# Products on TensorE ahead of two layer-norm waits in a two-layer decoder kernel

## The chip, the cores and the metric

The kernel runs on one NeuronCore of a Trainium2 chip. The metric is the device time of one execution in microseconds, the median of three runs. TensorE's clock is granted at one of two levels, 1.2 or 2.4 GHz; the profile gives it as a share of full speed, so 0.50 is half clock and 1.00 full clock.

## What is computed

A decoder of two post-norm layers runs over 32 sequences of 128 tokens with width 128. Each layer adds three sublayers to the stream, with a layer norm behind each. The first layer is what the change touches:

```python
x = _layernorm(x + _L0_attn_ref(x, ...))          # causal self-attention, 16 heads, alibi
x = _layernorm(x + _L0_xattn_ref(x, ctx, ctx, ...))  # cross-attention on 77 keys
x = _layernorm(x + _L0_ffn_ref(x, ...))           # 8 experts, top 2
x = _layernorm(x + _L1_attn_ref(x, ...))          # linear attention
x = _layernorm(x + _L1_xattn_ref(ctx, ctx, x, ...))  # sampled attention, 5 places per head
x = _layernorm(x + _L1_ffn_ref(x, ...))           # squared-relu MLP into a spiking unit
```

The layer norm is `(x - mean) / sqrt(var + 1e-5)` over the 128 channels of a token.

## The kernel before

The 32 sequences go in eight groups of B = 4, so a group is four tiles of 128 tokens by 128 channels. A group passes two halves: `first` is layer 0 (self-attention, cross-attention, experts), `second` is layer 1. While a group is in its second half, the next one is in its first. Each engine has its own program, and the order of steps on each engine is written out by hand: `schedule` lists the steps of the first half, and the table `BEHIND` says after which of them an engine puts which step of the second half. Engines meet at semaphores only.

The steps of the first half on TensorE are `xT0`, `prep1`, 22 steps `("a1", i)` of self-attention, `kv2` (keys and values of the cross-attention, from the context), `xT1`, `prep2` (its queries), 22 steps `("a2", i)`, `xT2`, `gates`, and 18 steps `("m", i)` of the experts. Each attention has 16 chunks of four heads: TensorE makes scores S from masked keys KM (L498), VectorE takes maxima and subtracts (L1016 to L1023), ScalarE takes the exponential (L738), TensorE transposes (L542), ScalarE copies out (L727), and TensorE multiplies with the values VM (L498). GpSimd builds the masked keys (L881).

The two places of the change are the steps `xT1` and `xT2`. There TensorE waits for the layer norm behind an attention and then transposes its result. The layer norm is a chain over two engines: the last product of the attention, y of sequence 3, then on VectorE the addition (L1045), four BN_STATS (L985), four BN_AGGR (L989), on GpSimd the addition and the power -0.5 (L871, L873), on VectorE the subtraction and the multiplication (L997, L998), then four transpositions on TensorE (L503), and ScalarE's copy to xT (L727).

```python
elif step == "xT1":
    pe.wait_ge(ln_ready.sem, ln_ready.at(g, 1))
    transpose_x(g, 1, xs)
```

From the second group on, steps of the second half stand around these places. The steps `("head", h)` on TensorE are the gathers of the sampled attention: 60 products of 80x32 bf16 each, `ps<-tab,hit` in the profile. VectorE prepares each one's operand (`hit`, L1292) and weighs its result (L1201), GpSimd adds (L934). One gather follows the transpositions of `xT1`, one follows `prep2`, two follow `("a2", 1)`; one stands ahead of `xT2` and one behind it.

A float32 product appears in the profile as two MATMUL records with two LDWEIGHTS; a transposition or a bf16 product appears as one. A PSUM bank holds 512 float32 columns. The products ("xT", 1) and ("xT", 2) go to bank 0, which the attention's scores of even chunks use before them.

Of the kernel before, what the change touches and what calls it, by code (L numbers as in the profile page):

```python
# [15 lines left out]
D = 128  # L16
# [188 lines left out]
def decoder(nc, a, out):  # L205
    NB = a["x"].shape[0]
    G = NB // B
    with ExitStack() as ctx:
        def sb(name, shape, dt=F32):
            return ctx.enter_context(nc.sbuf_tensor(name, shape, dt))  # L210
# [11 lines left out]
        def turn(g, name, n):  # L222
            k, before = banks.place[name]
            return g[0] * banks.turns[k] + (g[1] * banks.turns[k] + before + n)

        def bank_free(g, name):

            return turn(g, name, 1)
# [5 lines left out]
        def product_read(g, name):  # L234

            return turn(g, name, 2)

        def wr(name):

            return banks.written[banks.bank(name)]  # L240

        def em(name):

            return banks.emptied[banks.bank(name)]

        def ap(name):

            return ps[:, banks.bank(name), :]
# [18 lines left out]
        def packed(pack, rows=P):  # L267

            whole = sb(pack, [rows, sum(n for _, n in PACKS[pack])])
            at, arrays = 0, {}  # L270
            for name, n in PACKS[pack]:
                arrays[name] = whole[:, at:at + n]
                at += n
            return whole, arrays

        early, e_ = packed("early")
        ident, w1_qkv, w1_o = e_["ident"], e_["w1_qkv"], e_["w1_o"]
# [35 lines left out]
        xT = sb("xT", [D, T])  # L313
# [182 lines left out]
        def _(pe):  # L496
            def mm(o, lhsT, rhs, start=True, stop=True):
                return pe.matmul(o, lhsT, rhs, start=start, stop=stop)  # L498

            def transpose_x(g, s, src):  # L500
                pe.wait_ge(em(("xT", s)), bank_free(g, ("xT", s)))
                for b in range(B):
                    m = pe.transpose(ap(("xT", s))[:, b * P:(b + 1) * P], src[:, b, :], ident[:, :])  # L503
                m.then_inc(wr(("xT", s)), 1)

            def project(g, name, w, x):

                pe.wait_ge(em(name), bank_free(g, name))
                mm(ap(name)[:, 0:x.shape[-1] if len(x.shape) == 2 else x.shape[1] * x.shape[2]], w, x)\
                    .then_inc(wr(name), 1)  # L510

            def project_rows(g, name, w, x, n, m=P):

                pe.wait_ge(em(name), bank_free(g, name))
                for b in range(B):
                    last = mm(ap(name)[0:m, b * P:b * P + n], x(b), w)
                last.then_inc(wr(name), 1)

            def cols(t):
                return lambda b: t[:, b * P:(b + 1) * P]  # L520

            def attention(g, s, i):
# [22 lines left out]
                if 5 <= i < NCHUNK + 5:  # L545
# [10 lines left out]
                    if c == NCH - 1:  # L556
                        m.then_inc(wr(name), 1)

            def first(g, step):
                if step == ("a1", 0) and g is START:  # L560
                    pe.wait_ge(zeroed, NZ)
                if step == "kv2" and g is START:
                    pe.wait_ge(w2_loaded, 16 * NLOAD[1])
                if step == "xT0":
                    pe.wait_ge(x_loaded.sem, x_loaded.at(g, 16))
                    transpose_x(g, 0, xin)
                elif step == "prep1":
                    pe.wait_ge(em(("xT", 0)), product_read(g, ("xT", 0)))
                    project(g, "k1T", w1_qkv[:, D:2 * D], xT[:, :])
                    project(g, "q1T", w1_qkv[:, 0:D], xT[:, :])  # L570
                    project_rows(g, "v1", w1_qkv[:, 2 * D:3 * D], cols(xT), D)
                    pe.wait_ge(c_loaded.sem, c_loaded.at(g, 16))
                    pe.wait_ge(em("cT"), bank_free(g, "cT"))
                    for b in range(B):
                        m = pe.transpose(ap("cT")[:, b * P:b * P + NKEY], ctxin[:, b, :], ident[0:NKEY, 0:NKEY])
                    m.then_inc(wr("cT"), 1)
                elif step == "kv2":
                    project(g, "k2T", w2_k[:, :], cT[:, :, 1:1 + NKEY])
                    project_rows(g, "v2", w2_v[:, :], lambda b: cT[:, b, 1:1 + NKP], D, NKP)
                elif step == "xT1":  # L580
                    pe.wait_ge(ln_ready.sem, ln_ready.at(g, 1))
                    transpose_x(g, 1, xs)
                elif step == "prep2":
                    pe.wait_ge(em(("xT", 1)), product_read(g, ("xT", 1)))
                    project(g, "q2T", w2_q[:, :], xT[:, :])
                    pe.wait_ge(em("q2T"), product_read(g, "q2T"))
                elif step == "xT2":
                    pe.wait_ge(ln_ready.sem, ln_ready.at(g, 2))
                    transpose_x(g, 2, xs)
                elif step == "gates":  # L590
                    pe.wait_ge(em(("xT", 2)), product_read(g, ("xT", 2)))
                    project_rows(g, "gate", w3_gate[:, :], cols(xT), P)
                elif step[0] in ("a1", "a2"):
                    if step == ("a1", 0):
                        pe.wait_ge(em("q1T"), product_read(g, "q1T"))
                    attention(g, 1 if step[0] == "a1" else 2, step[1])
                elif step[0] == "tab":

                    p = step[1]
                    pe.wait_ge(em(("tab", p)), bank_free(g, ("tab", p)))  # L600
                    for j in range(2):
                        m = mm(ap(("tab", p))[0:NKP, j * 2 * D:(j + 1) * 2 * D], cT[:, 2 * p + j, 0:NKP], w5_kv[:, :])
                    m.then_inc(wr(("tab", p)), 1)
                elif step[0] == "m" and step[1] % 2 == 0 and step[1] < 2 * NE:
                    e = step[1] // 2
                    for c in range(NF):
                        name = ("h", e * NF + c)
                        pe.wait_ge(em(name), bank_free(g, name))
                        mm(ap(name), w3_fc[:, e, c * P:(c + 1) * P], xT[:, :]).then_inc(wr(name), 1)
                elif step[0] == "m" and step[1] % 2 == 1 and step[1] >= 3:  # L610
                    e = step[1] // 2 - 1
                    pe.wait_ge(em(("expert", e)), bank_free(g, ("expert", e)))
                    hidden = ("h", e * NF + NF - 1)
                    pe.wait_ge(em(hidden), product_read(g, hidden))
                    for b in range(B):
                        for c in range(NF):
                            m = mm(ap(("expert", e))[:, b * P:(b + 1) * P], hT[:, e % 2, c, b * P:(b + 1) * P],
                                   w3_proj[:, e, c, :], start=(c == 0), stop=(c == NF - 1))
                    m.then_inc(wr(("expert", e)), 1)
# [99 lines left out]

            pe.wait_ge(w_loaded, 16 * NLOAD[0])  # L720
            run(pe, "pe", first, second)

        @block.scalar
# [665 lines left out]
```

## Time and profile before

| what | value |
|---|---|
| time, median of 3 runs | 1776.39 us (1776.16 to 1777.23) |
| time of the profiled execution | 1774.85 us |
| its span | 1773.2 us |
| PE, DVE, ACT, POOL busy | 87%, 73%, 39%, 37% of the span |
| mean granted TensorE clock | 0.904 of full speed |

Engines: PE is TensorE's matrix multiplications, PEld its weight loads, DVE VectorE, ACT ScalarE, POOL GpSimd. A row of the timeline has the start in us, the length in us, the engine, the line in the kernel, the operation, out<-in, and the number of merged instructions; behind it in brackets the idle time of the engine ahead of it and what ended it.

### The profile page before, as it was taken

How to read it: one execution, taken by the hardware profiler on the slowest of the kernel's cores; microseconds unless marked ns; L12 is line 12 of the kernel's file. 1: busy time of each engine (PE TensorE's matmuls, PEld its weight loads, DVE VectorE, ACT ScalarE, POOL GpSimd, SP SyncE). 2: the span in 40 equal slices, each digit the busy share in tenths (PEclk: the TensorE clock that was granted, in tenths of full speed). 3: DMA queues.
4: the chain of work that ended last, by engine and by line, in shares of the span. 5: the costliest groups of instructions: out<-in, count | busy, mean ns of one | idle time of the engine just before them, and what ended most of it. 6: DMA issues, size and time to landing. Idle time of an engine off the chain costs nothing.

```text
span 1773.2 us, 38032 instructions
## 1 busy us (share of the span) xinstructions
PE 1541.8 (87%) x15424; PEld 1195.1 (67%) x15424; DVE 1302.6 (73%) x2856; ACT 684.2 (39%) x1381; POOL 652.3 (37%) x914
## 2 busy tenths in 40 slices
PE   6779979899889989899898998899898998989463
PEld 4556768667776668676686766866777766867352
DVE  4542779768786788867798597867888677985495
ACT  3443434435234343434343352353534343442100
POOL 8410743218420455207432083303552065320150
PEclk9889989999789998899898997899978998989656
DMA  6000022000310013100220003100031002200040
GB/s 212 1 1 21 1 77 77 13 16 1 100 54 12 16 29 93 34 12 16 68 67 25 22 1 96 58 12 16 4 111 40 12 16 59 76 20 18 27 126 6
DMA packets 28323, 73.85 MB, mean 42 GB/s; under 512 B 3288, under 2 KB 14584, under 8 KB 27768
## 3 DMA queue, kind: packets, MB, share of 16 engines
q1 hardware_dynamic: 28152, 71.42, 13.5%
q8 instruction: 125, 2.05, 0.5%
q14 instruction: 46, 0.38, 0.1%
HBM read 64.73 MB, written 2.75 MB: 38 GB/s over the span
## 4 chain that ended last, share of the span: by engine, by line
PE 63%; DVE 22%; issue 6%; ACT 5%; POOL 4%; DMA 1%; POOLq 0%; SPq 0%; DVEq 0%; ACTq 0%
PE ps L498 56%; PE ps L542 5%; DVE Pq L1016 3%; DVE mx L1019 2%; PE ps L503 2%; DVE stats L985 2%; DVE hit L1292 1%; DVE scratch L1268 1%; DVE xs L997 1%; POOL rs_x L873 1%; DVE xs L998 1%; DVE xs L1001 1%; DVE rden L1030 1%; POOL Pq L908 1%; POOL KM L881 1%
## 5 line engine op out<-in xcount | busy, mean ns | idle before, releaser
L498 PE MATMUL ps<-pt,VM 96*128 96x128 f32 (+1 forms) x2048 | 270.1, 276 | 2.0 <-issue 2.0
L934 POOL TENSOR_TENSOR scratch<-scratch 128x160 f32<-128x160 f32 x256 | 159.5, 641 | 286.9 <-DVE scratch L1201 285.5
L498 PEld LDWEIGHTS ps<-tab,hit 80*128 80x128 bf16 x7680 | 216.1, 100 | 64.2 <-DVE hit L1292 24.2
L498 PE MATMUL ps<-KM,qT 128*128 128x308 f32 (+1 forms) x512 | 244.2, 569 | 11.3 <-ACT cT L727 6.5
L498 PEld LDWEIGHTS ps<-w_proj,hT 128*128 128x128 f32 x2048 | 236.9, 192 | 23.4 <-issue 23.4
L498 PEld LDWEIGHTS ps<-pt,VM 96*128 96x128 f32 (+1 forms) x2048 | 248.2, 192 | 4.8 <-issue 1.9
L498 PE MATMUL ps<-tab,hit 80*128 80x32 bf16 x7680 | 219.1, 182 | 35.0 <-DVE hit L1292 21.4
L881 POOL TENSOR_TENSOR KM<-kT,early 128x512 f32<-128x512 f32 (+1 forms) x256 | 230.6, 910 | 44.0 <-PE ps L498 37.8
L498 PE MATMUL ps<-xT,w_fc 128*128 128x512 f32 x512 | 239.4, 608 | 6.0 <-ACT hT L789 6.0
L789 ACT ACTIVATE hT<-ps 128x512 f32<-128x512 f32 x256 | 152.1, 597 | 237.2 <-PE ps L498 237.1
L498 PE MATMUL ps<-w_proj,hT 128*128 128x128 f32 x2048 | 237.7, 275 | 0.0
L727 ACT COPY pt<-ps 128x512 f32<-128x512 f32 (+1 forms) x256 | 148.5, 580 | 177.0 <-PE ps L542 176.6
L738 ACT ACTIVATE Pq<-Pq 128x512 f32<-128x512 f32 (+1 forms) x256 | 140.3, 548 | 189.1 <-POOL Pq L908 107.6
L542 PEld LDWEIGHTS ps<-early,Pq 128*77 128x77 f32 (+1 forms) x1024 | 124.0, 146 | 102.3 <-issue 52.3
L542 PE MATMUL ps<-early,Pq 128*77 128x128 f32 (+1 forms) x1024 | 159.1, 279 | 18.5 <-ACT yo L727 17.0
L871 POOL TENSOR_TENSOR vare_y<-mv_y,power 128x4 f32<-128x4 f32 x24 | 4.8, 202 | 430.9 <-DVE mv_y L989 430.9
L498 PEld LDWEIGHTS ps<-xT,w_fc 128*128 128x128 f32 x512 | 82.9, 190 | 116.6 <-ACT hT L789 84.1
L1124 DVE SCALAR_TENSOR_TENSOR xb<-ps,gw,xb 128x128 f32<-128x128 f32 x224 | 63.1, 345 | 114.9 <-PE ps L498 114.7
L908 POOL TENSOR_TENSOR Pq<-Pq,mx 128x512 f32<-128x512 f32 x128 | 134.2, 1049 | 36.1 <-DVE mx L1019 36.1
L1292 DVE TENSOR_SCALAR hit<-hit,keys 80x2560 bf16<-80x2560 bf16 x128 | 132.3, 1034 | 11.2 <-DMA hit<-u_rows 10.5
L1201 DVE TENSOR_TENSOR scratch<-ps,w 128x320 f32<-128x320 f32 x256 | 114.8, 480 | 24.2 <-PE ps L498 23.9
L727 ACT COPY xT<-ps 128x512 f32<-128x512 f32 x48 | 28.1, 586 | 228.9 <-PE ps L503 228.9
(159 smaller groups left out, 2091.8 us busy)
## 6 DMA issues: line engine op xcount, KB each, us to landing
hit<-u_rows SPq DMA_DIRECT2D x128, 400.0 KB, 3.6
tab<-tab SPq DMA_DIRECT2D x8, 480.0 KB, 3.8
xin<-in_x_dram SPq DMA_DIRECT2D x8, 256.0 KB, 3.3
w_fc<-in_L_ffn_fc_w_dram SPq DMA_DIRECT2D x1, 2048.0 KB, 17.8
out_dram<-xs SPq DMA_DIRECT2D x16, 128.0 KB, 1.9
late<-in_late_dram SPq DMA_DIRECT2D x1, 1453.0 KB, 11.1
ctxin<-in_ctx_dram SPq DMA_DIRECT2D x8, 154.0 KB
hT<-in_mask_BxS_if_dram SPq DMA_DIRECT2D x1, 1232.0 KB, 13.1
```

The lines of the kernel that those rows point to most:

```text
L498: return pe.matmul(o, lhsT, rhs, start=start, stop=stop)
L542: m = pe.transpose(ap(("PT", s, k))[0:nk, n * P:(n + 1) * P], Pq[:, k % 4, n, 0:nk], ident[:, :])
L727: act.copy(dst, ap(name) if src is None else src).then_inc(em(name), 1)
L738: act.activation(Pq[:, k % 4, :, 0:nk], Pq[:, k % 4, :, 0:nk], ACT.Exp).then_inc(probs.sem, 1)
L789: act.activation(hT[:, e % 2, c, :], ap(name), ACT.Gelu).then_inc(em(name), 1)
L881: pool.tensor_tensor(KM[:, i % 4, :, 0:nk], spread_rows(kT[:, b * nk:(b + 1) * nk], HC), headmask[:, c * HC:(c + 1) * HC].unsqueeze(2).bro ...
L908: pool.tensor_tensor(Pq[:, k % 4, :, :], Pq[:, k % 4, :, :], mx[:, k % 4, :].unsqueeze(2).broadcast_to([P, HC, P]), ALU.subtract)\
L934: pool.tensor_tensor(kvs[:, h % HH, 2 * p:2 * p + 2, :, :].rearrange("q b n e -> q (b n) e"), gwt[:, k % 4, :, :, 0, :].rearrange("q b n e ...
L1016: dve.tensor_tensor(Pq[:, k % 4, :, :], src, bias1[:, c * HC:(c + 1) * HC, :], ALU.add)\
L1124: m = dve.scalar_tensor_tensor(out=ys[:, b, :], in0=ap(name)[:, b * P:(b + 1) * P], scalar=gw[:, b, e:e + 1], in1=(ys if e else xs)[:, b, ...
L1201: dve.tensor_tensor(gwt[:, k % 4, :, :, :, :].rearrange("q t n s e -> q t (n s) e"), src, bc(w, 2 * E), ALU.mult).then_inc(em(name), 1)
L1292: dve.tensor_scalar(rows, rows, keyrow[0:NR, 0:1], None, ALU.is_equal)\
```

## The change

A new helper `unread` waits until the bank of the named product is free and then multiplies the 128x128 identity with the 128x384 weights `w1_qkv`, n times, into the first 384 columns of that bank. Nothing reads these columns: the transpositions that follow overwrite the bank. It is called with n = 4 ahead of the wait of `xT1` and of `xT2`, once per group each, so 64 products in all. No semaphore is incremented.

```diff
+            def unread(g, name, n):
+
+                pe.wait_ge(em(name), bank_free(g, name))
+                for _ in range(n):
+                    mm(ap(name)[:, 0:3 * D], ident[:, :], w1_qkv[:, :])
+
@@
                 elif step == "xT1":
+                    unread(g, ("xT", 1), 4)
                     pe.wait_ge(ln_ready.sem, ln_ready.at(g, 1))
                     transpose_x(g, 1, xs)
@@
                 elif step == "xT2":
+                    unread(g, ("xT", 2), 4)
                     pe.wait_ge(ln_ready.sem, ln_ready.at(g, 2))
                     transpose_x(g, 2, xs)
```

TensorE's instructions around `xT1` of the second group, as changed (x4 counts float32 products, of two records each). `early` holds the identity and `w1_qkv`, `late` the other weights, `cT` the context, `xs` the normalized stream:

```order
L693 MATMUL ps<-early,scratch 80x128 x4
L498 MATMUL ps<-early,oT 128x128
L498 MATMUL ps<-cT,late 128x308
L498 MATMUL ps<-late,cT 96x128 x4
L498 MATMUL ps<-early 128x384 x4
L503 MATMUL ps<-early,xs 128x128 x4
L498 MATMUL ps<-tab,hit 128x32 x60
L498 MATMUL ps<-xT,late 128x512
L498 MATMUL ps<-tab,hit 128x32 x60
```

The row `ps<-early 128x384 x4` is new; it stands between the values of `kv2` and the transpositions, and the rest is as it was.

And TensorE's instructions around `xT2` of the same group, as changed:

```order
L498 MATMUL ps<-tab,hit 128x32 x120
L498 MATMUL ps<-late,oT 128x128
L498 MATMUL ps<-tab,hit 128x32 x60
L498 MATMUL ps<-early 128x384 x4
L503 MATMUL ps<-early,xs 128x128 x4
L498 MATMUL ps<-tab,hit 128x32 x60
L498 MATMUL ps<-w_gate,xT 128x128 x4
L498 MATMUL ps<-late,cT 96x256 x2
L498 MATMUL ps<-tab,hit 128x32 x60
```

Here the new row stands behind the gather that follows the last y, and ahead of the transpositions.

## Rows read from the trace of the kernel before

**Rows 1.** The page: busy time, TensorE's clock over 40 slices, the ending chain

```profile
PE 1541.8 (87%) x15424; PEld 1195.1 (67%) x15424; DVE 1302.6 (73%) x2856; ACT 684.2 (39%) x1381; POOL 652.3 (37%) x914
...
PEclk9889989999789998899898997899978998989656
...
PE 63%; DVE 22%; issue 6%; ACT 5%; POOL 4%; DMA 1%; POOLq 0%; SPq 0%; DVEq 0%; ACTq 0%
```

**Rows 2.** The waits of PE: total us, times, longest

```profile
PE ps L503 <- DVE xs L998: 62.2, 24, 5.4
```

**Rows 3.** Windows from xT1 to xT2 (first two), xT2 to xT1 (last)

```profile
250.00:314.50 64.50, 58.12 (x1018) 0.84 0.30 91
663.90:730.50 66.60, 59.02 (x1018) 0.83 0.30 88
...
522.20:663.90 141.70, 131.31 (x911) 0.97 0.06 16
```

**Rows 4.** Windows of PE: length, PE busy (count), granted clock, DMA share, GB/s

```profile
456.00:465.00 9.00, 8.31 (x130) 0.50 0.58 158
468.60:475.30 6.70, 6.70 (x118) 0.50 0.46 142
516.40:522.20 5.80, 1.79 (x60) 0.50 0.25 69
522.30:526.50 4.20, 4.20 (x72) 0.50 0.01 4
...
246.90:250.00 3.10, 0.00 (x0) 1.00 1.02 268
```

**Rows 5.** Timeline of the third group around xT1

```profile
452.00 1.91 PE L498 MATMUL ps<-late,cT 128*96 128x128 f32 x8
...
455.91 1.12 PE L503 MATMUL ps<-early,xs 128*128 128x128 f32 x4 [2.01 <-DVE xs L998]
...
458.47 2.05 PE L498 MATMUL ps<-xT,late 128*128 128x512 f32 x2
...
462.84 2.40 PE L498 MATMUL ps<-KM,qT 128*128 128x308 f32 x4
...
464.25 0.48 DVE L1022 TENSOR_REDUCE mx<-ps 128x4 f32<-128x308 f32 x1 [0.72 <-PE ps L498]
```

**Rows 6.** Timeline, records at full clock

```profile
477.61 0.60 PE L542 MATMUL ps<-early,Pq 128*77 128x128 f32 x4
...
478.05 1.06 PE L498 MATMUL ps<-pt,VM 96*128 96x128 f32 x8
...
478.94 0.68 PE L498 MATMUL ps<-KM,qT 128*128 128x308 f32 x2
...
528.99 3.77 PE L498 MATMUL ps<-xT,w_fc 128*128 128x512 f32 x8
```

**Rows 7.** Windows of all engines in the second group, behind xT1

```profile
260.00:270.00 10.00, 9.30 (x228) 8.13 (x225) 9.84 (x18) 1.87 (x4) 7.65 (x12) 0.81 0.42 128
```

**Rows 8.** Timeline, one operand preparation on DVE in the second and the third group

```profile
259.25 2.28 DVE L1292 TENSOR_SCALAR hit<-hit,keys 80x2560 bf16<-80x2560 bf16 x1
...
465.16 2.94 DVE L1292 TENSOR_SCALAR hit<-hit,keys 80x2560 bf16<-80x2560 bf16 x1
```

**Rows 9.** Timeline of the third group around xT2

```profile
522.25 1.12 PE L503 MATMUL ps<-early,xs 128*128 128x128 f32 x4 [3.89 <-DVE xs L998]
...
524.80 1.97 PE L498 MATMUL ps<-w_gate,xT 128*128 128x128 f32 x8
...
526.81 0.19 DVE L1054 COPY Pq<-ps 128x32 f32<-128x32 f32 x1 [1.32 <-PE ps L498]
```

**Rows 10.** Timeline of the first group, xT1 and xT2

```profile
69.37 1.12 PE L503 MATMUL ps<-early,xs 128*128 128x128 f32 x4 [4.03 <-DVE xs L998]
...
75.43 0.48 DVE L1022 TENSOR_REDUCE mx<-ps 128x4 f32<-128x308 f32 x1 [2.03 <-PE ps L498]
...
120.49 1.12 PE L503 MATMUL ps<-early,xs 128*128 128x128 f32 x4 [4.54 <-DVE xs L998]
```

## The prediction

> **What bounds the kernel.** The page comes first. TensorE is busy for 87% of the span, VectorE for 73%, and of the chain that ended last 63% is PE's and 22% DVE's [rows 1]. The reader should see in the same group that PEclk does not stay at 9: in each group of sequences it falls for a slice or two. The waits of PE come next: the largest entry is the transpositions (L503) waiting for the layer norm's last multiplication (L998), 62.2 us in 24 waits [rows 2]. Sixteen of these are the places of the change, the others are xT3, which the change leaves alone.
>
> Then the windows. From xT1 to xT2 a group takes 64.5 to 66.6 us at a mean clock of 0.84 to 0.83, and from xT2 to the next xT1 141.7 us at 0.97 [rows 3]. With two levels of 0.50 and 1.00, 0.83 over 66.6 us means 22.6 us at half clock, 0.97 over 141.7 us another 8.5 us: some 31 of 208 us per group. The windows show where. Around xT1 of the third group the clock is 0.50 up to 465.0 and again from 468.6 to 475.3, and around xT2 from 516.4 to 526.5 [rows 4]. What PE did before: in 516.4 to 522.2 it was busy for 1.79 of 5.8 us, then for all 4.2 us of the next window, and the clock was 1.00 again behind it. In the second group PE stood idle from 246.9 to 250.0 at full clock, and behind that idle time the clock was at half.
>
> So the waits cost twice: as idle time, which the layer norm's chain sets and no product of TensorE shortens, and as half clock for the work behind them. The change can touch only the second.
>
> **What the four products cost.** Eight records of 128 columns take 1.06 us at full clock [rows 6] and 1.91 us at half clock [rows 5]. The 0.85 us between them are 0.106 us per record, and since half clock doubles the spacing, that is also the spacing at full clock. A record of 384 columns is three of these, 0.32 us, and the eight records of one call are 2.55 us at full and 5.1 us at half clock. Sixteen calls put 41 to 82 us of work on the busiest engine. They read the identity and the weights, both in place since the start, and no other engine waits for them. The added wait for bank 0 ends long before: VectorE has read the last even score several steps before it makes the operand of the last y, for which PE has already waited.
>
> What is queued behind them are the transpositions. In the third group PE has 2.01 us to wait at xT1 [rows 5] and 3.89 us at xT2, both at half clock [rows 9]; in the second it has 3.1 us at full clock [rows 4]; in the first 4.03 and 4.54 us [rows 10]. Against these the products fit where the clock is full, save for 0.5 us in the third group. Where it stays at half they end 3.1 us late at xT1 and 1.2 us late at xT2. Between these ends I take 0.6 us at xT1 and 0.4 us at xT2 as a mean over the groups, nearer to the full-clock end, because the fill is dense from its first record and 4.2 us of dense work had brought the clock back [rows 4].
>
> **What full clock gives back behind xT1.** In the third group the path is transpositions, xT, the queries, qT, a gather, the first scores, and VectorE's first maximum at 464.25, which is 8.3 us behind 455.91 [rows 5]. At full clock four transpositions take 0.60 us in place of 1.12 us, two records of 512 columns a quarter of 3.77 us, 0.94 us, in place of 2.05 us, and the first pair of scores 0.68 us [rows 6], where at half clock 1.41 us lie between its start and VectorE's maximum. That is 0.5 us, 1.1 us and, as a little of the 1.41 us is a hand-over, 0.5 us: 2.1 us. VectorE is what follows, busy for 9.84 of 10 us in the second group from 260 on [rows 7], so an earlier first score starts a full queue earlier and the 2.1 us should stay.
>
> The second stretch at half clock, 468.6 to 475.3, has PE busy throughout [rows 4]. The interval of the fourth group is 2.1 us longer than the second's [rows 3], and a shorter stretch at half clock is what separates them. Its price is therefore between 0 (it stays as it is) and 2.1 us (it goes where it was longest); I take 0.9 us, since its cause is further downstream, in waits for VectorE, which the change leaves. xT1 then gives 2.1 + 0.9 - 0.6 = 2.4 us.
>
> **What it gives behind xT2.** Here the path goes over the gates: VectorE's copy of their logits is at 526.81, and the expert stage's first activations wait for it through ScalarE. Transpositions give 0.5 us, and eight gate records 1.97 us against 1.06 us [rows 6, 9], which is 0.9 us; 1.4 - 0.4 = 1.0 us. The fill may also start before the clock has fallen, and then the end is the same 1.4 us.
>
> **The sum.** Seven groups at 3.4 us are 23.8 us. The first group has no gathers, and both its waits are longer than the 2.55 us: 0.5 + 1.1 + 0.4 = 2.0 us up to its first maximum, which is at 75.43 [rows 10], and 1.4 us at its gates, 3.4 us. Together 27.2 us. Against the profiled execution's 1774.85 us this is 1747.7 us; the median of the runs is 1.5 us above that execution, within their scatter, and I forecast 1748 us.
>
> **A rule that speaks for less.** By rows, half clock covers 19% of the span (a mean of 0.904). The Trainium skill, "TensorE: Matmul & The Clock Gate", Part 1, says that for modelling "the ramp penalty is <1% of a typical kernel span". By that rule the whole penalty would be at most 17.7 us, an estimate from that page, and the time could not fall below some 1757 us. The share of half clock in this trace speaks against it, but it counts time at half clock and not what that time costs.
>
> **Rivals.**
>
> *The start of the cross-attention swallows it (20%).* VectorE is full there [rows 7], and its preparation of one gather operand took 2.28 us in one group and 2.94 us in another [rows 8], under the same work. If VectorE and GpSimd set the pace of this stage whatever PE's clock, xT1 gives nothing and its overrun is hidden too. Eight times 1.0 us at xT2 and 2 us in the first group, without gathers, are 10 us: 1765 us. For it: the 9.84 of 10 us. Against it: the intervals of 64.5 and 66.6 us, which differ under the same work. The rule above lies between this and my forecast.
>
> *The second stretch goes too (12%).* If full clock through xT1 keeps it up behind, a group gains 2.1 + 2.1 + 1.4 us less 0.3 us, 5.3 us, and the total is 7 x 5.3 + 3.4 = 40.5 us: 1734 us. The far bound is all 31 us of a group at full clock and on the path, 15.5 us each; nothing in the trace bears that out.
>
> *Slower: the fill runs at half clock and ends late (8%).* If the clock does not rise on these products, since they multiply by the identity or since what PE did before the wait decides, each group pays 3.1 + 1.2 = 4.3 us and gets nothing back: seven are 30 us, 1805 us. This decides from the point at which the overrun passes 2.4 to 3.0 us at xT1. For it: in the third group the clock is at half before the wait begins. Against it: the second group, where it was still full and the fill would be hidden.
>
> *Nothing (7%).* Overruns of 2 to 3 us at xT1 balance the savings: 1771 to 1778 us.
>
> **Numbers.** My forecast has 53%, and by itself 1738 to 1758 us. Slower has 8%, nothing 7%, and all others are faster, so faster by over 0.2% (3.6 us, about what a measurement of this kernel can tell) has 85%. The range takes in the second stretch at the low end and most of the first rival at the high end: 1732 to 1768 us.
>
> **What would show it.** If I am right, the granted clock is 1.00 for most of the 9 us behind xT1's transpositions and for the 4 us behind xT2's; L503 starts at most 1 us after L998 ends; the first maximum comes 6 to 7 us behind the transpositions and not 8.3; the interval from xT1 to xT2 falls from some 66 to some 63 us; and from xT2 to xT1 it loses only 1 us. L503's waits for L998 fall from 62 us to under 30. I am wrong if the eight records take 5 us, if L503 starts over 2 us after L998, or if the first scores come earlier and S of the later chunks do not.

## The result and the profile after

The changed kernel takes 1764.86 us (median of four, 1763.14 to 1765.62), beside 1776.81 us for the kernel before on the same chip: a ratio of 0.9929, 95% interval 0.9912 to 0.9946. That is a gain of 12 us where 28 were forecast. The profiled execution has a span of 1763.5 us. The time lies inside the range of 1732 to 1768 us, and at the first rival's 1765 us.

The page of the changed kernel, busy times and clock as in [rows 1]:

```profile
PE 1567.4 (89%) x15552; PEld 1205.9 (68%) x15552; DVE 1312.3 (74%) x2856; ACT 684.0 (39%) x1381; POOL 653.0 (37%) x914
...
PEclk9999989999899999999999999999999999999656
```

VectorE has the same 2856 instructions and yet is busy 9.7 us longer. TensorE's clock is nearly always at 9: the mean granted clock is 0.938 where it was 0.904, and with two levels of 0.5 and 1 that is 219 us at half clock where it was 340 us.

Its windows, TensorE alone: two intervals from xT1 to xT2, and one from xT2 to the next xT1.

```profile
247.40:313.30 65.90, 61.25 (x1028) 0.90 0.28 85
454.40:519.60 65.20, 60.28 (x1027) 0.92 0.28 85
...
519.60:660.20 140.60, 131.81 (x919) 1.00 0.06 16
```

From xT2 to xT1 a group is 1.1 us or 0.6 us shorter than the 141.7 us of [rows 3], at full clock. From xT1 to xT2 the clock rose from 0.83 to 0.90 and 0.92, and the interval stayed where it was: 65.2 to 66.2 us in the seven groups with gathers, 64.5 to 66.7 us before. The first group, which has no gathers, did gain; its windows from xT1 to xT2, before and after:

```profile
69.37:120.49 51.12, 40.60 (x238) 0.83 0.00 1
70.63:118.42 47.79, 40.77 (x246) 0.93 0.00 1
```

The longest waits of TensorE:

```profile
PE ps L498 <- DVE hit L1300: 33.6, 20, 2.9
...
PE ps L503 <- DVE xs L1006: 11.4, 12, 5.4
```

The wait for the layer norm fell from 62.2 us [rows 2] to 11.4 us. The wait for VectorE's preparation of the gather operands (`hit`, line 1292 before, 1300 now) was 21.4 us and is 33.6 us: a wait took the place of the one that was filled. The timeline of the fourth group behind xT1 shows it, all three engines:

```profile
656.86 2.75 PE L498 MATMUL ps<-early 128*128 128x384 f32 x8
...
660.17 0.66 PE L503 MATMUL ps<-early,xs 128*128 128x128 f32 x4 [0.56 <-DVE xs L1006]
...
665.80 1.28 PE L498 MATMUL ps<-KM,qT 128*128 128x308 f32 x4
...
666.60 0.48 DVE L1030 TENSOR_REDUCE mx<-ps 128x4 f32<-128x308 f32 x1
666.73 1.08 POOL L861 TENSOR_TENSOR xb<-xs,rows 128x512 f32<-128x512 f32 x1
...
667.51 3.92 DVE L1300 TENSOR_SCALAR hit<-hit,keys 80x2560 bf16<-80x2560 bf16 x1
...
667.77 2.01 POOL L889 TENSOR_TENSOR KM<-kT,early 128x308 f32<-128x308 f32 x3
669.75 1.00 POOL L942 TENSOR_TENSOR scratch<-scratch 128x160 f32<-128x160 f32 x2
670.72 1.28 POOL L889 TENSOR_TENSOR KM<-kT,early 128x308 f32<-128x308 f32 x1
...
671.49 1.78 PE L498 MATMUL ps<-tab,hit 80*128 80x32 bf16 x60 [2.90 <-DVE hit L1300]
```

The eight records take 2.75 us, the transpositions start 0.06 us behind the layer norm, and the first maximum comes 6.4 us behind them in place of 8.3 us [rows 5]. Up to here the steps are as forecast. Then VectorE's preparation of the gather operand, for which 0.88 us is the median of its 128 instructions, takes 3.92 us. It begins while GpSimd adds the residual, at the head of seven GpSimd instructions that run from 666.73 to 672.00 without a gap. It ends at 671.43, beside the seventh, which is itself stretched to 1.28 us where the same operation takes 0.70 us when nothing stands in its way. TensorE's next gather waits 2.9 us for it. In [rows 8] the same operation, begun later, had taken 2.28 and 2.94 us, and in the fourth group of the kernel before 3.39 us:

```profile
673.10 3.39 DVE L1292 TENSOR_SCALAR hit<-hit,keys 80x2560 bf16<-80x2560 bf16 x1
```

VectorE's later maxima show how much of the earlier start is left. These are the second and the last one of the third group, two rows before and two after:

```profile
470.51 0.46 DVE L1022 TENSOR_REDUCE mx<-ps 128x4 f32<-128x308 f32 x1
...
502.60 0.48 DVE L1022 TENSOR_REDUCE mx<-ps 128x4 f32<-128x308 f32 x1 [0.29 <-PE ps L542]
...
467.78 0.46 DVE L1030 TENSOR_REDUCE mx<-ps 128x4 f32<-128x308 f32 x1
...
499.97 0.48 DVE L1030 TENSOR_REDUCE mx<-ps 128x4 f32<-128x308 f32 x1 [0.30 <-PE ps L542]
```

The transpositions of xT1 start at 455.91 before and at 454.42 after. So the first maximum comes 2.3 us sooner behind them, the second 1.2 us and the last one 1.1 us. Over the seven groups the mean is 2.0 us for the first, 0.9 us for the second and 0.7 us for the last. Some 0.5 us of this goes at xT2, whose transpositions start up to 1.0 us late behind the products.

### The profile page after: what moved, and what is told of

Its sections match the earlier page's. It is cut to its first block, busy times and chain, and to the rows that moved or that the text cites. A ratio compares the mean times of both kernels' runs of the same rounds, so it can differ in the third digit from the quotient of the medians.

```text
span 1763.5 us, 38288 instructions
## 1 busy us (share of the span) xinstructions
PE 1567.4 (89%) x15552; PEld 1205.9 (68%) x15552; DVE 1312.3 (74%) x2856; ACT 684.0 (39%) x1381; POOL 653.0 (37%) x914
## 3 DMA queue, kind: packets, MB, share of 16 engines
HBM read 64.73 MB, written 2.75 MB: 38 GB/s over the span
## 4 chain that ended last, share of the span: by engine, by line
PE 64%; DVE 21%; issue 6%; ACT 5%; POOL 3%; DMA 1%; POOLq 0%; SPq 0%; DVEq 0%; ACTq 0%
PE ps L498 57%; PE ps L542 5%; DVE Pq L1024 3%; DVE hit L1300 2%; DVE mx L1027 2%; DVE scratch L1276 2%; DVE stats L993 1%; DVE xs L1009 1%; DVE rden L1038 1%; DVE xs L1005 1%; POOL Pq L916 1%; PE ps L503 1%; POOL rs_x L881 1%; DVE xs L1006 1%; POOL KM L889 1%
## 5 line engine op out<-in xcount | busy, mean ns | idle before, releaser
L498 PEld LDWEIGHTS ps<-tab,hit 80*128 80x128 bf16 x7680 | 212.1, 98 | 69.1 <-DVE hit L1300 38.5
L498 PE MATMUL ps<-tab,hit 80*128 80x32 bf16 x7680 | 216.0, 180 | 47.2 <-DVE hit L1300 33.6
L498 PE MATMUL ps<-KM,qT 128*128 128x308 f32 (+1 forms) x512 | 235.0, 548 | 12.1 <-ACT cT L735 6.5
L1300 DVE TENSOR_SCALAR hit<-hit,keys 80x2560 bf16<-80x2560 bf16 x128 | 141.2, 1104 | 9.3 <-DMA hit<-u_rows 8.4
```

What stands on the lines that cost most here:

```text
L1300: dve.tensor_scalar(rows, rows, keyrow[0:NR, 0:1], None, ALU.is_equal)\
```

## The experiments

Two theories stood at first. **C**: the preparation on VectorE and GpSimd's work exclude each other, so it ends with GpSimd's unbroken sequence and not with TensorE's scores. **P**: the gain is lost on TensorE, in late transpositions and in the second stretch at half clock. A third came later, **G**: GpSimd's own work is the pace, so that idle time given to it is added. Each ratio is against the kernel before, with its 95% interval.

### One place alone

```diff
 # e1_xt1_only
-                    unread(g, ("xT", 2), 4)
 # e2_xt2_only
-                    unread(g, ("xT", 1), 4)
```

> The products stand ahead of xT1 only. Theory C (VectorE's preparation of the fourth gather operand, L1300, takes 3.9 us in place of 2.3 to 2.9 because GpSimd is working, so that full clock behind xT1 gives nothing in the groups with gathers): only the first group gains, 1772 to 1775 us against 1776.4. Theory P (what is lost is lost on TensorE, by late transpositions and by the second stretch at half clock): xT1 gives its share of the gain, about half of the 12 us, 1768 to 1771 us.

> The products stand ahead of xT2 only. Theory C: most of the gain is here, 8 to 10 us, 1766 to 1768 us. Theory P: about half, 1770 to 1773 us. L1300's longest stays at 2.3 to 3.4 us in both.

Measured: 1775.87 us for xT1 alone, ratio 0.9994 (0.9983 to 1.0004), and 1767.12 us for xT2 alone, 0.9948 (0.9933 to 0.9962). The products ahead of xT2 give 9 us, those ahead of xT1 about 1 us, as C expected. With xT1 alone the preparation took up to 4.65 us, where at most 3.4 us were expected, and with xT2 alone 2.94 us at most. The 1 us is a balance: with xT1 alone the transpositions start 1.0 us late in six of the eight groups, the first group gains 4.0 us up to xT2, and the other seven gain 0.5 us each there.

### The fourth preparation ahead of the first scores

```diff
-                    if h < H:
-                        k = h % RING_H
+                    for j in {2: (2, 3), 3: (), H: ()}.get(h, (h,)):
+                        k = j % RING_H
```

> The changed kernel, with VectorE preparing the fourth gather operand right behind the third, ahead of the first scores. Theory C: the operation no longer stands in GpSimd's unbroken stretch and takes about 1 us; the second scores come some 3 us sooner, and seven groups gain 2 to 3 us each: 1743 to 1752 us. Theory P: PE is the bound there, 1761 to 1765 us.

> The same early preparation in the kernel before, without the products. Theory C: before, the operation took 2.3 to 3.4 us, so this gives 1 to 2 us per group, 1762 to 1770 us, and the products are then worth more than 12 us on top (the third kernel of this call against this one: 15 to 20 us). Theory P: 1774 to 1778 us, and the products still worth 12 us.

Measured: 1768.83 us, ratio 0.9959 (0.9944 to 0.9973), where the change has 0.9929 (0.9912 to 0.9946) and C expected 1743 to 1752 us; and without the products 1779.92 us, 1.0008 (0.9998 to 1.0019), where C expected 1762 to 1770 us. C missed both times; where the gain went is in the trace. VectorE and GpSimd in the fifth group of the first kernel:

```profile
877.59 5.27 DVE L1300 TENSOR_SCALAR hit<-hit,keys 80x2560 bf16<-80x2560 bf16 x1
...
875.87 1.08 POOL L861 TENSOR_TENSOR xb<-xs,rows 128x512 f32<-128x512 f32 x1
876.91 2.01 POOL L889 TENSOR_TENSOR KM<-kT,early 128x308 f32<-128x308 f32 x3
878.89 1.00 POOL L942 TENSOR_TENSOR scratch<-scratch 128x160 f32<-128x160 f32 x2
879.86 0.70 POOL L889 TENSOR_TENSOR KM<-kT,early 128x308 f32<-128x308 f32 x1
880.52 1.00 POOL L942 TENSOR_TENSOR scratch<-scratch 128x160 f32<-128x160 f32 x2
881.49 0.69 POOL L889 TENSOR_TENSOR KM<-kT,early 128x308 f32<-128x308 f32 x1
883.34 1.01 POOL L942 TENSOR_TENSOR scratch<-scratch 128x160 f32<-128x160 f32 x2 [1.16 <-DVE scratch L1209]
```

The fourth preparation was out of the way and the third chunk's scores came 3 us sooner, 9.4 us behind xT1 in place of 12.5 us. But then the fifth preparation stood in GpSimd's sequence and took 5.27 us. It ended at 882.86, in GpSimd's first gap. Here the next operation of the kind met the sequence, and TensorE waited for that one.

### GpSimd's sequence shorter, or broken

```diff
 # e5_residual_later
-                        residual(xb, xs, b2_o, xb_ready)   # in prep2
+                    if s == 2 and i == 6:
+                        pool.wait_ge(ln_ready.sem, ln_ready.at(g, 1))
+                        residual(xb, xs, b2_o, xb_ready)
 # e9_pool_waits_twice, and e8_pool_waits_before without unread
+                    if s == 2 and i in (0, 2) and g is not START:
+                        pool.wait_ge(hit_ready.sem, hit_ready.at((0, g[1] - 1), 4 + i // 2))
                     if i + 2 < NCHUNK:
                         mask_keys(g, s, i + 2)
```

> The changed kernel, with GpSimd's residual addition of the cross-attention (L861, 1.08 us) moved from its place ahead of the third masked keys to six chunks later, so that its unbroken stretch behind xT1 ends one operation sooner. Theory C (VectorE's bf16 preparation L1300 ends only when GpSimd pauses): the long one lasts 2.8 us in place of 3.9, the third scores come 1.1 us sooner, and the time is 1757 to 1762 us. Theory P (TensorE's own pace): 1763 to 1766 us, and L1300 stays at 3.9.

> The changed kernel, with GpSimd waiting for the fourth gather operand ahead of the third masked keys and for the fifth ahead of the fifth, so that it is idle while VectorE prepares them. Theory C: no L1300 takes over 1.5 us, the fourth scores come some 3 us sooner, 1745 to 1754 us. Rival G (GpSimd's own work is the pace, its idle time is added): no gain or a loss, 1764 to 1772 us. Theory P: 1764 us.

> The same two waits of GpSimd in the kernel before, without the products. Theory C: 1.4 to 2 us per group, 1762 to 1768 us; the products ahead of xT1 and xT2 are then worth some 14 to 18 us on top, more than the 12 us without the waits. Rival G: 1776 to 1784 us.

Measured: with the residual later 1753.86 us, ratio 0.9875 (0.9858 to 0.9892). One GpSimd operation of 1.08 us fewer in the sequence took the same time off the preparation, 2.88 us for 3.92 us in five of seven groups. The gain over the change is 11 us, more than the 3 to 8 us that C expected; what the rest comes from is not shown. With the two waits 1750.82 us, ratio 0.9859 (0.9842 to 0.9876), inside the 1745 to 1754 us of C, and no preparation takes over 1.7 us. The fourth group of it:

```profile
662.42 1.67 DVE L1302 TENSOR_SCALAR hit<-hit,keys 80x2560 bf16<-80x2560 bf16 x1
...
664.15 1.68 PE L498 MATMUL ps<-tab,hit 80*128 80x32 bf16 x60 [0.56 <-DVE hit L1302]
664.17 1.36 POOL L889 TENSOR_TENSOR KM<-kT,early 128x308 f32<-128x308 f32 x2 [0.76 <-DVE hit L1302]
```

GpSimd stands idle for 0.76 us and TensorE waits 0.56 us in place of 2.90 us. From xT1 to xT2 a group now takes 63.6 to 64.1 us, and over the span half clock falls from 219 to 182 us.

The same waits without the products give nothing: 1774.64 us, 0.9992 (0.9981 to 1.0003), where C expected 1762 to 1768 us. The third group of that kernel shows a cause:

```profile
467.19 1.36 POOL L881 TENSOR_TENSOR KM<-kT,early 128x308 f32<-128x308 f32 x2 [2.31 <-DVE hit L1294]
...
470.60 0.97 DVE L1203 TENSOR_TENSOR scratch<-ps,w 128x320 f32<-128x320 f32 x2 [1.37 <-POOL scratch L936]
...
472.61 1.75 PE L498 MATMUL ps<-KM,qT 128*128 128x308 f32 x3 [1.16 <-DVE Pq L1025]
```

Since the first scores are late at half clock, GpSimd stands idle for 2.31 us until the preparation begins. VectorE then waits for GpSimd's addition, and TensorE for VectorE's subtraction. So C missed here, and G comes nearest: the idle time comes back. That the late scores are the whole reason is argued from this group, not tested. The products are thus worth 12 us without the waits, and 24 us with them (0.9859 against 0.9992).

```diff
 # e10_waits_xt2_only: e9_pool_waits_twice and
-                    unread(g, ("xT", 1), 4)
```

> The kernel with GpSimd's two waits (1750.8 us), without the products ahead of xT1. Theory C: with VectorE's preparations out of GpSimd's way full clock behind xT1 is worth the 2.1 us per group that the prediction gave it, so taking it away costs 12 to 16 us: 1763 to 1767 us. If xT1's products are still worth no more than the 1 us that they were worth alone, 1751 to 1754 us.

Measured: 1764.61 us, ratio 0.9920 (0.9900 to 0.9939). Against 0.9859 the products ahead of xT1 are now worth 0.6%, 11 us. Without the waits, and also on top of those ahead of xT2, they are worth 0.9948 less 0.9929, which is 0.2% or 3 us, and these two intervals overlap. The two ratios with the waits come from different runs of the kernel before; the medians give 14 us. The third group from xT1 to xT2, without and with the products ahead of xT1:

```profile
454.10:519.60 65.50, 62.27 (x1026) 0.87 0.31 89
450.20:514.00 63.80, 59.81 (x1026) 0.95 0.32 93
```

Over the seven groups the interval falls by 1.7 us. In both kernels the waits stand, so it is the full clock behind xT1 that earns this, once VectorE is free to use it.

### How many products, and of what kind

```diff
 # e6_two_each
-                    unread(g, ("xT", 1), 4)
+                    unread(g, ("xT", 1), 2)
-                    unread(g, ("xT", 2), 4)
+                    unread(g, ("xT", 2), 2)
 # e11_transpositions: in unread, for each product
-                    mm(ap(name)[:, 0:3 * D], ident[:, :], w1_qkv[:, :])
+                    for c in range(6):
+                        pe.transpose(ap(name)[:, c % 3 * P:(c % 3 + 1) * P],
+                                     w1_qkv[:, c % 3 * P:(c % 3 + 1) * P], ident[:, :])
```

> The changed kernel with two products in place of four at both places. If the late transpositions (1.0 us in about half of the 16 waits) are what the products cost, this gives back some 7 us of them as long as the clock still rises: 1758 to 1762 us. If two products are too few to bring the clock back, the half-clock time goes up from 220 towards 340 us and the time is 1768 to 1775 us.

> The changed kernel, with each product of 128x384 replaced by six transpositions of 128x128, so that a call is 24 records and the same columns times spacing (2.6 us at full clock). If transpositions hold the clock as products do, the time is that of the change, 1763 to 1766 us, and half clock is about 220 us of the span. If they don't count, half clock stays at 320 to 340 us, the transpositions of xs start up to 3 us late, and the time is 1785 to 1805 us.

Measured: with two products 1773.13 us, ratio 0.9985 (0.9972 to 0.9998). The transpositions of xs are never late, and still most of the gain is gone: the mean clock is 0.922, 276 us at half clock over a span of 1770.0 us. Behind xT2, where four products had brought the interval to the next xT1 from 141.7 to 140.8 us in the mean, two leave it at 141.9 us. Lateness is the price of the fill and the clock is what it buys, and two products don't buy enough.

With transpositions 1763.88 us, ratio 0.9915 (0.9899 to 0.9932), and a mean clock of 0.938, as with the products. The fill and what follows it in the fourth group:

```profile
655.96 2.78 PE L564 MATMUL ps<-early 128*128 128x128 f32 x24
659.27 0.66 PE L503 MATMUL ps<-early,xs 128*128 128x128 f32 x4 [0.53 <-DVE xs L1008]
```

24 transpositions take 2.78 us where eight records of the products take 2.75 us, and they hold full clock as well. The Trainium skill, "TensorE: Matmul & The Clock Gate", Part 4, says that full clock does not engage for transpose-mode, since it doesn't count as busy in the same way. By that the time would have been the 1785 to 1805 us of the expectation. The trace does not agree: these float32 transpositions held full clock, 0.938 in the mean and 1763.88 us, and the measurement decides.

### On top of the waits

```diff
 # e12_waits_residual_later: e9_pool_waits_twice with the residual of e5_residual_later
 # e13_waits_third_place: e9_pool_waits_twice and
+                if s == 2 and i == 3:
+                    unread(g, ("PT", 2, 0), 2)
```

> GpSimd's two waits and its residual addition six chunks later, together, with the products. Theory C: both took VectorE's wait away, so together they give little more: 1746 to 1751 us. If GpSimd's own work is now the pace, its 1.08 us earlier end gives seven times 1 us: 1743 to 1745 us.

> The kernel with GpSimd's two waits, and two more unread products per group ahead of the fourth chunk's scores in the cross-attention, where PE stands idle for 1.6 us. If the second stretch at half clock is still paid for, it goes, half-clock time falls from 183 to about 130 us, and the time falls by 5 to 12 us to 1739 to 1746 us. If that stretch lies beside VectorE's work, 1748 to 1753 us.

Measured: 1751.79 us, ratio 0.9849 (0.9834 to 0.9863), and 1751.55 us, ratio 0.9852 (0.9832 to 0.9873), both within the interval of the two waits alone. The first is 1 us above the 1746 to 1751 us that C expected and far from the 1743 to 1745 us of GpSimd's pace: together, the two edits give no more than the waits alone. In the second kernel the two products did not keep the clock up: the mean is 0.949 in place of 0.948. So it doesn't tell what the second stretch at half clock costs, and that stays open.

## Why the prediction was wrong

**The cost of the products** held. From the start of the first record to the next instruction's they took 2.6 us at full and 5.0 us at half clock, for 2.55 and 5.1 forecast. The transpositions behind them were late in nine of sixteen places, by 0.4 to 1.0 us, 7.7 us in all, or 0.5 us a place against 0.6 and 0.4. In the third group they start at half clock and the clock rises while they run; the layer norm ends at 453.40 and the transpositions start at 454.42:

```profile
450.68 3.90 PE L498 MATMUL ps<-early 128*128 128x384 f32 x8
454.42 0.60 PE L503 MATMUL ps<-early,xs 128*128 128x128 f32 x4
```

**The clock** did what was forecast behind xT1's transpositions and xT2's. The slower rival, that the clock would not rise on products with the identity, is shown wrong by the 121 us less at half clock.

**xT2** gave 9 us by itself for the 8.4 us (seven times 1.0 and 1.4) that the sum had. **The first group** brought its first maximum forward by the 2.0 us of the sum, and without gathers this even grew, to 4.0 us at the last one.

**xT1** is where it failed. The step was: VectorE "is what follows, busy for 9.84 of 10 us", so an earlier first score "starts a full queue earlier and the 2.1 us should stay". The first maximum did come 1.8 to 2.3 us sooner. But VectorE's 9.84 us were not all work. One of its operations was waiting out GpSimd's sequence. GpSimd's residual addition in it begins only 0.2 to 0.6 us sooner in six of the seven groups (1.4 us in the fourth), and the operation simply began its wait sooner: 3.5 to 3.9 us in place of 2.3 to 3.4 us. The sum had 2.1 us a group on this step and 0.9 us on the next one; 0.7 us of the two is left at the last maximum. [rows 8] had the sign of it, one operation at 2.28 and 2.94 us under the same work, and the first rival named it; I gave that rival 20%.

**The second stretch** was to be shortened, for 0.9 us a group. It was not: TensorE waits up to 2.9 us for the preparation ahead of it. The third group has two windows behind xT1, and the second has a mean clock of 0.65, which is half clock for 70% of it:

```profile
458.60:465.20 6.60, 3.88 (x114) 1.00 0.43 133
465.30:475.00 9.70, 9.61 (x193) 0.65 0.27 88
```

That is 6.8 us at half clock, as long as the 6.7 us of [rows 4]. What this stretch costs, no run here shows.

**The first rival** was right in time and mostly in mechanism: VectorE and GpSimd set the pace behind xT1. Its number is partly luck: it had the overrun at xT1 hidden and 2 us for the first group, and the overrun showed (from xT2 to the next xT1 a group takes 140.8 us, and 140.4 us without the products ahead of xT1) while the first group gave more.

The rule that I weighed from the Trainium skill, "TensorE: Matmul & The Clock Gate", Part 1, was a ramp penalty below 1% of a typical span. The 0.7% of the change as it stands is inside it. With GpSimd's waits the products are worth 1.3% over the same kernel without them (0.9859 against 0.9992), which is outside, and the measurement decides.

That the preparation and GpSimd exclude each other is shown by three edits of GpSimd's or VectorE's order, each of which moved its length. The 2.88 us and the under 1.7 us had been expected to within 0.2 us; the 5.27 us of the fifth preparation had not. What resource it is, no run here shows. The Trainium skill, "SBUF — State Buffer", "Who interferes with whom", names one: VectorE and GpSimd share a port pair, and between GpSimd and a VectorE instruction in a 2-port mode, whoever issues first holds it for the whole instruction while the other blocks. Whether the preparation runs in such a mode, no run here shows. The trace agrees that one blocks, and shows more: VectorE stayed blocked through six consecutive instructions of GpSimd, not through the one that was running, and the seventh was stretched while VectorE's ran.

## What to carry to other kernels

A busy engine is not a queue of fixed work: look for one operation with several durations, and ask what runs beside its long ones before you count on it to pass an earlier start on. Filling a wait of TensorE with unread work can pay, if it is long enough to bring the clock back and the engines behind it can use the clock; otherwise the gain turns into a wait downstream. Edits that give nothing alone can be worth much together, so test a fix both with and without the change that it is to unlock.

## What the runs showed of the hardware

- An 80x2560 bf16 TENSOR_SCALAR on VectorE that takes 0.88 us lasted 3.4 to 5.3 us while GpSimd ran six to nine TENSOR_TENSOR instructions back to back. It ended 0.7 us behind the start of GpSimd's gap, or beside the one instruction that it stretched from 0.70 to 1.28 us. TENSOR_REDUCE from PSUM kept its 0.48 us beside the same GpSimd work.
- 128x128 float32 transpositions with the identity held TensorE at full clock like float32 products did: a mean of 0.938 with either.
- Four products of 128x384 per wait brought the time at half clock from 340 to 219 us, two of them only to 276 us.
